# Early attention score strips of keys 0-511: differences, Relu and a fused add-and-maximum, with a new order of pieces

## The diff under test

For a strip of keys 0-511 of one head, TensorE now writes two blocks of 256 columns into the bank: the difference q k[0:256] - q k[256:512] (accumulated from `q` and a negated copy `neg_q`), and q k[256:512]. ScalarE writes the Relu of the difference of both banks of a double strip to SBUF (`over`). VectorE, once for each head, adds the second block to it and takes the maximum in one `tensor_tensor_reduce`, since max(a, b) = relu(a - b) + b. ScalarE makes `neg_q` once. All tables of the order are replaced.

```diff
-FILL_AT = (97.3, 99.6, 99.8, 100.7, 103.1, 103.3, 106.4, 108.4, 108.7, 109.2, 112.3, 114.0, 115.8, 117.6,
-           118.0, 119.5, 119.8, 120.1, 121.0, 122.1, 123.9, 125.1, 126.8, 127.9)
-READ_AT = (99.4, 100.7, 101.8, 102.9, 105.4, 106.5, 107.7, 111.0, 112.7, 113.8, 115.0, 116.1, 117.2, 118.3,
-           119.5, 120.6, 122.3, 123.4, 125.0, 126.2, 127.3, 128.4, 129.6, 130.7)
+FILL_AT = (106.4, 107.2, 107.5, 110.0, 110.3, 112.2, 112.5, 114.7, 116.7, 117.1, 119.5, 120.9, 121.7, 122.8,
+           123.6, 124.8, 125.3, 125.7, 127.9, 128.2, 128.7, 129.8, 131.6, 133.3)
+READ_AT = (108.8, 109.8, 110.7, 111.7, 113.9, 115.0, 115.9, 119.0, 120.4, 121.3, 122.3, 123.2, 124.1, 125.0,
+           125.9, 126.8, 127.2, 128.3, 130.0, 131.6, 132.8, 133.9, 135.0, 136.2)
+RAISE_AT = (107.7, 108.2, 109.5, 110.6, 111.6, 113.9, 114.4, 115.8, 116.3, 119.4, 121.2, 121.7, 123.0, 123.6,
+            124.5, 125.6)
+NEGATE_AT = (105.0,)
...
-        run([((14.4, 35.1, 48.7, 74.6), build_segments),
-             ((37.1, -34.9, -1.9, 29.4), late_loads),
-             ((76.6, 87.4, 104.2, 120.4), store_qk),
-             ((78.4, 92.2, 112.7, 127.2), load_qk)])
-
-    def scalar(act):
+        run([((21.3, 41.4, 56.0, 80.7), build_segments),
+             ((23.3, -34.9, -1.9, 29.4), late_loads),
+             ((82.7, 93.5, 113.1, 128.6), store_qk),
+             ((83.1, 98.3, 119.3, 134.0), load_qk)])
...
+             ((35.9, 49.3, 62.9, 72.6, 84.8, 94.6, 99.3, 103.9), copy_y)],
+            early=[(at, lambda n: raised(act, n)) for at in RAISE_AT] + [(at, lambda n: negated(act)) for at in NEGATE_AT])
...
-        run([((18.1, 33.5, 41.8, 54.1, 61.6, 73.6, 82.4, 89.8), inputs_of_tile),
-             ((32.8, 41.2, 53.5, 61.0, 73.0, 81.7, 89.2, 96.7), scale_state)])
+        run([((22.0, 40.8, 49.1, 62.0, 71.7, 83.0, 90.7, 98.5), inputs_of_tile),
+             ((40.2, 48.4, 61.4, 71.1, 82.3, 90.1, 97.8, 105.6), scale_state)])
...
+    neg_q = sb("neg_q", [P, AH // 2, COLS], BF16)
+    over = sb("over", [P, 2, 2, PAIR])
...
+    folded = [entry for entry in early if STRIPS[0][entry[2]][0] == 0]
+    assert len(folded) == len(RAISE_AT) and folded == early[0:len(folded)]
...
+            if n == 0:
+                pe.wait_ge(neg_q_ready, 1)
+            if entry in folded:
+                first_keys, other_keys = slice(0, PAIR), slice(PAIR, 2 * PAIR)
+                for cols, lhs, keys, start, stop in ((first_keys, q, first_keys, True, False),
+                                                     (first_keys, neg_q, other_keys, False, True),
+                                                     (other_keys, q, other_keys, True, True)):
+                    for beside in range(len(kind)):
+                        _, t, heads = STRIPS[0][entry[2] + beside]
+                        _, pair, odd = heads_of(of)[heads.start]
+                        last = MM(bank[:, bank_of[entry] + beside, cols],
+                                  lhs[half_rows(odd), pair, t * P:(t + 1) * P],
+                                  k[half_rows(odd), pair, keys], start=start, stop=stop)
+            for beside in range(0 if entry in folded else len(kind)):
...
+    def negate_queries(act):
+
+        for landed in ssm["q_loaded"][0:2]:
+            act.wait_ge(landed, 16)
+        nc.scalar.mul(neg_q[:], q[:, :, 0:COLS], -1.0).then_inc(neg_q_ready, 1)
+
+    def raise_early(act, n):
+
+        entry = early[n]
+        act.wait_ge(strip_filled, n + 1)
+        if n >= 2:
+            entry_read(act, early[n - 2])
+        nc.scalar.activation(over[:, n % 2, :, :], bank[:, bank_of[entry]:bank_of[entry] + 2, 0:PAIR],
+                             ACT.Relu).then_inc(over_ready, 1)
...
-            if kind == "ss":
+            if entry in folded:
+                dve.wait_ge(over_ready, n + 1)
+                for beside in range(len(kind)):
+                    _, t, heads = STRIPS[0][entry[2] + beside]
+                    at_max = t * HEADS + heads.start
+                    last = V.tensor_tensor_reduce(
+                        out=over[:, n % 2, beside, :], in0=over[:, n % 2, beside, :],
+                        in1=bank[:, bank_of[entry] + beside, PAIR:2 * PAIR], scale=1.0, scalar=-3e38,
+                        op0=ALU.add, op1=ALU.max, accum_out=row_max[:, of, r, at_max:at_max + 1])
+                last.then_inc(strip_read, 1)
+            elif kind == "ss":
...
-            ssm["scalar"](act)
+            ssm["scalar"](act, ffn["raise_early"], ffn["negate_queries"])
```

More of the change, by code:

```diff
@@ L117, in state_space_and_qkv @@
     USES_AT = (
[L118 to L129, removed]
+        {"xn": (8.0, 22.3, 41.3, 62.4),
+         "bc": (11.6, 29.1, 43.6, 65.3),
+         "cs": (18.9, 38.0, 52.3, 78.2),
+         "g": (57.1, 80.1, 99.4, 114.1),
+         "out": (58.7, 83.0, 100.9, 115.6),
+         "n2": (71.3, 90.3, 109.7, 124.3),
+         "qv": (73.3, 91.5, 110.8, 126.6)},
+        {"dt": (8.7, 28.3, 43.0, 66.4),
+         "x": (13.7, 30.6, 51.2, 67.9),
+         "sums": (19.4, 35.6, 54.1, 76.6),
+         "z": (22.8, 40.3, 57.8, 79.1),
+         "k": (72.8, 92.3, 111.7, 127.4)})
     number = [{(use, u): n for n, (_, use, u) in enumerate(sorted((at, use, u) for use, places in uses.items()
@@ L427, in load_qk, with scalar @@
             sp.dma_start(keep["q"][:, :, of_q], q_pairs[:, :, of_q]).then_inc(q_loaded[v], 16)
-        run([((14.4, 35.1, 48.7, 74.6), build_segments),
-             ((37.1, -34.9, -1.9, 29.4), late_loads),
-             ((76.6, 87.4, 104.2, 120.4), store_qk),
-             ((78.4, 92.2, 112.7, 127.2), load_qk)])
-    def scalar(act):
+        run([((21.3, 41.4, 56.0, 80.7), build_segments),
+             ((23.3, -34.9, -1.9, 29.4), late_loads),
+             ((82.7, 93.5, 113.1, 128.6), store_qk),
+             ((83.1, 98.3, 119.3, 134.0), load_qk)])
+    def scalar(act, raised, negated):
         A = nc.scalar.activation
@@ L610, in second_part @@
             nc.scalar.copy(qk_part[:, 1, :], qk_rest[:]).then_inc(part1_ready, 1)
[L612 to L634, removed]
@@ new lines, in scalar @@
+        run([((8.9, 26.7, 41.5, 64.2), modulate),
+             ((17.2, -7.6, 25.4, 56.7), other_rstd),
+             ((15.4, -19.3, 13.7, 45.0), negate_A),
+             ((13.8, 31.6, 47.8, 66.5), copy_channels(0, 'bc', slice(2, 4))),
+             ((12.3, 30.1, 44.9, 68.5), softplus_exp),
+             ((15.8, 33.2, 52.4, 70.7), copy_channels(1, 'x', slice(0, 2))),
+             ((15.2, 31.4, 47.7, 73.0), softplus_ln),
+             ((21.4, 37.7, 55.9, 78.4), decay),
+             ((24.6, 42.3, 58.9, 81.4), silus),
+             ((54.4, 77.9, 97.2, 111.1), rstd_of_y),
+             ((56.4, 78.9, 97.8, 113.0), scale_y),
+             ((58.0, 80.9, 100.2, 114.9), copy_gT),
+             ((63.2, 85.5, 103.4, 118.4), rstd_of_x1),
+             ((68.7, 87.4, 106.6, 120.1), rms_of_h2),
+             ((70.0, 88.5, 108.7, 122.3), scale_h2),
+             ((72.2, 90.8, 110.1, 125.1), copy_n2T),
+             ((74.7, 92.8, 112.4, 127.9), first_part),
+             ((74.4, 92.5, 112.2, 127.6), copy_v),
+             ((76.8, 94.2, 115.4, 130.2), second_part),
+             ((28.5, 34.9, 45.1, 57.3, 64.7, 80.1, 86.0, 95.6), copy_rows),
+             ((26.2, 44.1, 47.1, 62.4, 68.0, 84.3, 89.4, 95.0), exponential(0)),
+             ((30.3, 46.7, 50.1, 63.7, 73.2, 86.9, 93.3, 98.8), exponential(1)),
+             ((35.9, 49.3, 62.9, 72.6, 84.8, 94.6, 99.3, 103.9), copy_y)],
+            early=[(at, lambda n: raised(act, n)) for at in RAISE_AT] + [(at, lambda n: negated(act)) for at in NEGATE_AT])
@@ L933, in second_rest @@
             V.tensor_tensor(qk_part[:, 2, :], qk_rest[:], qk_part[:, 1, :], ALU.subtract).then_inc(split_ready, 1)
[L935 to L962, removed]
@@ new lines, in vector @@
+        run([((6.9, 21.9, 24.5, 47.7), normalise_x),
+             ((12.2, -15.1, 17.9, 49.2), other_means),
+             ((6.6, -41.3, -8.3, 23.0), widen_c),
+             ((22.4, 0.6, 33.6, 64.9), copy_gates),
+             ((10.2, 29.5, 44.4, 67.6), dt_raw),
+             ((14.0, 31.0, 45.6, 70.8), dt_sum),
+             ((16.9, 33.1, 51.1, 73.9), dt_last),
+             ((19.6, 39.5, 54.3, 79.0), split_sums),
+             ((15.4, 34.2, 56.6, 68.6), tap((2, 3), 0)),
+             ((16.1, 35.5, 57.4, 70.0), tap((2, 3), 1)),
+             ((21.1, 36.3, 59.0, 80.6), tap((2, 3), 2)),
+             ((17.6, 37.1, 58.2, 75.1), tap((0, 1), 0)),
+             ((23.0, 37.9, 59.7, 81.4), tap((0, 1), 1)),
+             ((23.8, 41.8, 60.5, 82.1), tap((0, 1), 2)),
+             ((30.0, 44.3, 62.4, 103.6), keep_halo),
+             ((25.0, 16.1, 49.1, 80.4), make_gates),
+             ((54.1, 77.6, 96.9, 109.2), mean_of_y),
+             ((55.9, 78.2, 97.2, 112.1), gate_y),
+             ((61.3, 84.3, 102.1, 117.2), add_output),
+             ((65.9, 85.5, 103.7, 118.4), gate_h2),
+             ((68.1, 86.5, 104.6, 119.4), shift_h2),
+             ((76.1, 93.5, 113.3, 129.5), first_rest),
```

(29 more changed lines are left out.)

## What the kernel has to compute

```python
scores = jnp.einsum('bqhd,bkhd->bhqk', q, k) * scale
probs = jax.nn.softmax(scores, axis=-1)      # subtracts the row maximum
out = jnp.einsum('bhqk,bkhd->bqhd', probs, v).reshape(B, S, H)
```

## The kernel as it stood

| what | value |
|---|---|
| time, median of 3 runs | 289.1 us (288.56 to 301.13) |
| the profiled execution's own time | 286.26 us |
| span of the profiled core (slowest of 8) | 284.4 us (281.4 to 284.4 us) |
| TensorE busy | 229.9 us (81%) |
| VectorE busy | 218.8 us (77%) |
| ScalarE busy | 162.0 us (57%) |
| GpSimd busy | 72.4 us (25%) |
| 140 to 150 us: VectorE, ScalarE, TensorE busy; granted clock | 10.00, 1.33, 5.45 us; 0.67 |

### One profiled run, no edit

How to read it: one execution, slowest core, us unless ns; L and a number is a source line. 1 busy time by engine, 2 the same in 40 slices (tenths; PEclk the granted TensorE clock), 3 DMA queues, 4 the chain that set the end, 5 groups by cost and what they waited for, 6 DMA issues and landing times.

```text
span 284.4 us, 6539 instructions; the slowest of 8 cores (281.4 to 284.4 us)
## 1 busy us (share of the span) xinstructions
PE 229.9 (81%) x2512; PEld 144.1 (51%) x2512; DVE 218.8 (77%) x509; ACT 162.0 (57%) x293; POOL 72.4 (25%) x120
## 2 busy tenths in 40 slices
PE   1688697796968876774943899999999899999993
PEld 1465464473646455332400454434444438889993
DVE  2597791979999999799999778897888623568554
ACT  4437607459656964342200588898889694636210
POOL 9001727355773798500000120101010100000000
PEclk9997868699999999767575799999999999999999
DMA  5950006100000436112325750000000000000000
GB/s 107 247 118 5 2 6 137 41 9 7 7 0 6 108 102 173 26 43 57 95 75 128 254 195 0 2 3 1 2 2 2 0 2 0 0 2 2 21 0 18
DMA packets 26643, 14.28 MB, mean 50 GB/s; under 512 B 13332, under 2 KB 25236, under 8 KB 26228
## 3 DMA queue, kind: packets, MB, share of 16 engines
q1 hardware_dynamic: 26612, 13.86, 18.7%
HBM read 11.04 MB, written 3.60 MB: 51 GB/s over the span
## 4 chain that ended last, share of the span: by engine, by line
PE 40%; POOL 19%; issue 16%; DVE 16%; ACT 6%; DMA 1%; SPq 0%; POOLq 0%; DVEq 0%; ACTq 0%
PE bank L1509 9%; PE bank L1522 9%; DVE row_max L1681 9%; POOL x_pad L657 8%; POOL x_to L667 6%; PE bank L1492 5%; PE bank L1538 5%; DVE row_max L1685 4%; PE bank L1442 4%; POOL x_dt L650 2%; POOL x_ds L662 2%; PE bank L1005 1%; DMA w_modT<-in_wmod 1%; ACT seg_mix L1609 1%; PE bank L1450 1%
## 5 line engine op out<-in xcount | busy, mean ns | idle before, releaser
L1609 ACT ACTIVATE seg_mix<-bank 128x1024 f32<-128x1024 f32 x64 | 62.3, 1026 | 23.5 <-PE bank L1492 23.0
L1685 DVE TENSOR_REDUCE row_max<-bank 128x1 f32<-128x512 f32 (+1 forms) x72 | 46.1, 683 | 6.7 <-PE bank L1442 6.3
L1442 PE MATMUL bank<-k,q 64*128 64x512 bf16 (+1 forms) x160 | 34.5, 403 | 11.4 <-DVE row_max L1681 10.5
L1509 PE MATMUL bank<-seg_mix,v 128*32 128x256 f32 x512 | 34.3, 385 | 0.0
L1681 DVE TENSOR_REDUCE row_max<-bank 128x2 f32<-128x1024 f32 (+1 forms) x28 | 32.4, 1211 | 0.0
L1492 PE MATMUL bank<-q,k 64*128 64x256 bf16 x256 | 26.7, 277 | 0.8 <-ACT seg_mix L1609 0.7
L1636 POOL CAST max_rows<-neg_max 128x8 bf16<-128x8 f32 x8 | 1.7, 218 | 97.1 <-DVE neg_max L1693 97.1
L1743 DVE TENSOR_TENSOR seg_rhs<-seg_rhs,bank 128x512 f32<-128x512 f32 x16 | 11.0, 687 | 16.7 <-ACT seg_rhs L1594 15.3
L657 POOL TENSOR_TENSOR x_pad<-rows,dt 32x256 f32<-32x256 f32 x32 | 23.1, 721 | 2.0
L1594 ACT ACTIVATE seg_rhs<-bank 128x512 f32<-128x512 f32 x16 | 9.6, 597 | 23.5 <-PE bank L1522 23.4
L801 DVE SCALAR_TENSOR_TENSOR conv<-pre,conv_w,conv 128x256 f32<-128x256 f32 x48 | 22.1, 519 | 0.4 <-ACT conv L489 0.4
(11 more groups left out here) (204 smaller groups left out, 452.8 us busy)
## 6 DMA issues: line engine op xcount, KB each, us to landing
k<-k_stack SPq DMA_DIRECT2D x3, 512.0 KB, 4.7
q<-q_stack SPq DMA_DIRECT2D x4, 256.0 KB, 4.7
x_pad<-in_w_T SPq DMA_DIRECT2D x1, 1024.0 KB, 8.0
xc<-in_w_T SPq DMA_DIRECT2D x1, 1024.0 KB, 11.2
x_to<-in_w_T SPq DMA_DIRECT2D x1, 1024.0 KB, 13.2
seg_rhs<-in_neg_delta SPq DMA_DIRECT2D x4, 192.0 KB
k_stack<-qk_part SPq DMA_DIRECT2D x4, 192.0 KB, 2.1
x_all<-in_u_own SPq DMA_DIRECT2D x1, 512.0 KB, 6.0
```

The lines of the kernel that those rows point to most:

```text
L1442: last = MM(bank[:, bank_of[entry] + beside, i * (end - begin):(i + 1) * (end - begin)], q[half_rows(odd), pair, queries(of, slice(t * P, ...
L1509: last = MM(bank[32 * h:32 * h + 32, 6, 0:COLS], v_pad[:, kt, u % QUADS * HEADS + h, :], probs[:, n % RING, slot_of(h), :], start=(kt == 0 ...
L1609: A(probs[:, n % RING, :, :].rearrange("p h s -> p (h s)"), bank[:, 2 * (n % 2):2 * (n % 2) + 2, :].rearrange("p k s -> p (k s)"), ACT.Exp ...
L1685: V.tensor_reduce(row_max[:, of, r, t * HEADS + heads.start:t * HEADS + heads.stop:heads.step], frm.rearrange("p (h s) -> p h s", h=len(he ...
```

## On the chip

Faster: a run takes 1.3% less time than it did.

| what | before | after |
|---|---|---|
| time, median | 289.1 us, the three runs above | 285.36 us (284.4 to 285.64, four runs) |
| ratio of the times | | 0.9874, 95% interval 0.9832 to 0.9916 |
| the profiled execution's own time | 286.26 us | 284.4 us |
| span of the slowest core | 284.4 us | 282.6 us (278.9 to 282.6 us) |
| busy: TensorE, VectorE | 229.9, 218.8 us | 230.0, 217.3 us |

The kernel became about 1% faster. The runs of before at 301.13 and, measured later, 302.96 us were disturbed and are not in the ratio, so it rests on two runs of before, 288.56 and 289.1 us, whose mean is about 3.6 us above that of the four after.

A forecast was written before the change was run, and what follows sets the result against it. The prediction took VectorE to set the pace where the change acts. About 1 us with the loads unmoved and 2 us from queueing and order were summed to about 2.8 us, giving 286.3 us, within 282.5 to 290.0 in 8 of 10.

The forecast's parts named there:

- VectorE sets the pace of the strips: Strips of keys 0-511: VectorE sets the pace, with sixteen reductions of 1024 elements at 1211 ns, 18.5 us in all.
- The fold saves VectorE 6.1 us: Strips of keys 0-511: two fused operations, about 0.83 us a double strip, replace each reduction; 16 x 0.38 = 6.1 us less.
- Relu 0.59 us, six products 0.7 to 0.9 us: Each double strip: ScalarE's Relu about 0.59 us, TensorE's three pairs of products 0.7 to 0.9 us, not above VectorE's cost.
- Emptied sooner, VectorE waits for the last keys, so about 1 us is won with the loads unmoved: Strips of the last keys: VectorE, emptied sooner, would wait for loads issued at 148.02; only about 1 us won.
- The feeding pieces queue less, 2 us: Before the key loads: pieces feeding them queue behind VectorE's reductions; shorter queueing and the new order give another 2 us.
- The new order of the stage before may add or take two: Stage before the strips: its new order may add or take two us, beside the sum of about 2.8 us.
- It would come out slower if the fused operation cost 0.6 us and the chain through three engines starved VectorE: Strips: fused operation about 0.6 us, VectorE starved 0.2 us a double strip: about 292.5 us; slower by over 2%, chance 0.06.
- Its terms of 1 and 2 us: Strips and key loads: about 1 us with the loads unmoved, another 2 us for shorter queueing and the new order.

## Afterwards

### Why the prediction came near in its time and was wrong in its steps

The main cause first. The kernel after took 285.36 us against 289.1 us, and the gain in the strips is made by the fold (differences, Relu and fused add-and-maximum in place of reductions) and the new order of the strip stage together. Alone, the fold measured 1.0063 and the new order 1.0076 times the kernel before; together they measured 0.9874. From the end of the state-space layer to the first exponential the kernel before takes 40.2 us, the fold in the old order, with its Relus one table unit ahead of their reads, 40.7, the new order without it 41.3, both together 36.4 us (means of eight cores). Which pieces of the new order the fold needs was not taken apart, and no better place for the Relus in the old order was tried.

- *VectorE sets the pace of the strips.* Right: between the end of the layer and the issue of the last key loads it was busy for 27.70 of 27.80 us on core 3.
- *The fold saves VectorE 6.1 us.* The direction held; this term was too small. I priced both operations by their durations, 1.21 and 2 x 0.41 us, but an operation starts before the row of the last one ends: reductions follow each other in 1.14 us, fused operations in 0.34 us. That is 7.4 us.
- *Relu 0.59 us, six products 0.7 to 0.9 us.* Right: 0.595 us, and for the six products at half the full clock (granted clock 0.50), from 139.90 us to the end of the last at 140.72 us, 0.82 us. At the full clock (1.00) the six took 0.50 us (134.61 to 135.11 us), less than predicted. The negation of 1.91 us on ScalarE had no price in the prediction. It lies on the chain of waits of the kernel after.
- *Emptied sooner, VectorE waits for the last keys, so about 1 us is won with the loads unmoved.* This step failed. With that wait taken away altogether the kernel took 285.3 us and the stretch from the load issue to the first exponential stayed at 10.4 us. It is VectorE's own list of reductions that fills it, and this stretch is 1.2 us shorter because the new tables have one reduction fewer there, seven instead of eight, not because of the fold: it is 11.6 us with the fold in the old order and 10.4 us with the new order and no fold. The prediction saw slack up to the end of a row of reductions at 154.36 us, but the next reduction starts at 154.28 us, and the first unit's maximum waits for it.
- *The feeding pieces queue less, 2 us.* In size this is what happened, 28.6 us down to 26.0 us from the end of the layer to the load issue. But I gave it to shorter queueing and the order as if the freed time would turn into progress by itself. In the old order it turned into idle time: on core 3 VectorE idled 7.96 us of this stretch, 5.6 us of it before fused operations whose Relu was not done, while ScalarE stood 4.3 us before Relus whose products were not there. With most of the Relus moved still earlier the kernel took 297.17 us; ScalarE then stood 8.1 us before such Relus (core 5), and the granted clock in the stretch fell too, from 0.82 to 0.62 on core 3. In the new order the fold shortens the same stretch from 30.8 to 26.0 us. The failed idea is that the time saved on one engine has a value independent of the fixed lists of the other two.
- *The new order of the stage before may add or take two.* It added 3.8 us: the layer ends at 120.5 us instead of 116.7 us (119.5 to 120.6 us in the kernels with this layer). With the old order of the layer put back under the new strips it ended at 117.2 us and the kernel took 0.9827 of the time of before. A wait of 3.1 us for the input ahead of the first dt work is part of it; moved away, the layer ended at 118.8 us. The remainder was not taken apart. VectorE was busy 98.0 us up to the end of the layer instead of 95.3, and 95.2 us with the old order put back, but no run shows that this is the cause.
- *It would come out slower if the fused operation cost 0.6 us and the chain through three engines starved VectorE.* The price did not come true, 0.34 us, but the starving did in the old order: VectorE's idle time up to the load issue was 7.1 us in the mean of the cores, 0.45 us for each of the sixteen double strips and more than the 0.2 us of the prediction, and that kernel took 1.0063 times the time of before.
- *Left out:* the new order behind the first exponential. It gave 1.4 us in the mean, and with only this order put back the kernel took 0.9972 of the time of before. The smaller distance of the slowest core from the mean, 1.6 us instead of 2.5, had no term either.

So the forecast of 286.3 us lay close to the measured 285.36 us by luck, through errors that cancelled. Its terms of 1 and 2 us, which make 3 and not the 2.8 us of its sum, met 1.2 us from another cause and 2.6 us. Against them stood a cost of 3.8 us where zero was assumed, and 1.4 us behind the first exponential had no term. By the two profiles that makes 1.4 us less in the mean of the cores (1.7 us by the runs); the rest of the measured difference is the slowest core's.

The Trainium skill, page "PSUM — Partial Sum Buffer", section "Engine vs sequencer instructions", says that the queues of ScalarE and VectorE are strictly first in, first out. The traces agree: VectorE stood 5.6 us in eight waits for Relus in the old order, with later pieces of its list behind them, and 1.8 us in five in the new one.

### What to carry to other kernels

Where each engine works through a fixed list, an operation that moves from one engine to a chain of three is to be judged together with the lists: measure the busy and the idle time of the pacing engine up to the transfer that matters, since saved work that comes back as idle time buys nothing. When a diff changes a table for the whole kernel, split the span at landmarks that both kernels have before crediting anything; here a loss of 3.8 us and a gain of 5.2 us hid behind a difference of 1.4 us in the mean span. Take the landmarks from several runs where you can: one that should have been equal differed by up to 1.1 us between kernels. To see whether a wait gates a stage, take it away: a wait of 1.0 us on TensorE was worth nothing while VectorE had a full list. Look also where a shortened list went: one reduction fewer behind the loads was one more ahead of them.

### What the runs showed of the hardware that was not expected

A fused add-and-maximum over 256 float32 elements, one operand from PSUM, lasts 417 ns by its row, followed by a row of 82 ns that reads the accumulator, and still one starts every 0.34 us. A row's duration is no price for operations that follow each other without a wait: the reduction over 1024 elements lasts 1.21 us and one starts every 1.14 us.

The Trainium skill, page "VectorE: DVE Perf Modes", section "The TRN2 errata — SBUF-src ops pay a fixed extra latency per instruction", gives (N+151)/0.96 ns for a float32 elementwise addition of two tensors; the estimate for 256 elements is 424 ns, and the fused operation's 417 ns is near it, though one of its operands is in PSUM. The starts 0.34 us apart are below both.
